# Gathered rows reach VectorE through an identity matmul and a PSUM bank, in a message-passing kernel on one Trainium2 core

## The chip, the core and the metric

The kernel runs on one core of a Trainium2 chip. Its engines are TensorE (PE, matmuls), VectorE (DVE), ScalarE (ACT), GpSimd (POOL) and SyncE (SP), each with its own instruction queue; they meet through semaphores. SBUF is the on-chip memory that all of them read, PSUM the one that matmuls write. The metric is the device time of one execution in microseconds (us); lower is better. A PE instruction in the trace is a weight load (PEld) and a matmul (PE); an f32 matmul stands there as two of each.

## The reference, cut to what matters

Four graph layers follow each other on 6250 nodes with 32 features and 200000 edges. Each gathers the source node's row for every edge, changes it, and sums it at the target node. The change touches the second layer, run for six steps, where each edge has a 32 x 32 matrix of its own, made from a 128-vector `eh`:

```python
eh = jax.nn.relu(e_feat @ en1_w.T + en1_b)
w_e = (eh @ en2_w.T + en2_b).reshape(-1, D, D)
for _ in range(STEPS):                                   # 6
    msg = jnp.einsum('ei,eio->eo', out[src], w_e)
    agg = jax.ops.segment_sum(msg, dst, num_segments=n_nodes) + conv_bias
    m = jax.nn.relu(agg)
    h = _gru_cell(m, h, gru_wih, gru_whh, gru_bih, gru_bhh)
    out = h
```

The other layers use a plain gather and sum: three steps in the first, one each in the third and the fourth.

## The kernel before, in words

At the start the edges are sorted into tiles of 128 slots, each tile with the edges of 16 neighbouring target nodes (the scatter stage, with GpSimd's indirect DMAs at L270, and VectorE's L166, L324 and L333 beside them). Then `eh` is computed once for all edges and kept in DRAM. After that every step is one call of `edge_pass`, followed by a short stage that adds the tiles' sums to their nodes. `edge_pass` is called eleven times: five times plain (`edge_matrices=False`, here called plain passes) and six times with `edge_matrices=True` (matrix passes).

A pass runs over 62 x 4 = 248 batches of eight tiles (1024 edges). The buffers of a batch are `xs`, `mask`, `eh`, `s` and `part`, four each (index `h`), and `spread`, `g`, `pj`, two each (`h % 2`). All five engines run the loop on their own; the order within an engine is the one written, and semaphores link them. For batch n of a matrix pass:

- SyncE loads the indices (L625) and, when `outer` of batch n - 4 is done, the 512 KB of `eh` (L630).
- GpSimd gathers the eight tiles' rows into `xs[h]`, eight indirect DMAs (L611). Before that it waits for the indices, for `summed` and for `made` of batch n - 4, whose buffer it takes.
- VectorE makes the 0/1 mask of target nodes (L648), waits until the rows are there (`gathered`), and multiplies rows by mask into `spread`, 128 x 4096 numbers, one instruction (L660), which counts up `made`.
- TensorE runs four steps. `sum_rows` (L683) multiplies rows and mask, eight small matmuls, and counts up `summed`. `outer` (L694) multiplies `eh` by `spread`, eight matmuls of 512 columns into four banks. `group` (L705) applies `en2` to the copies of the banks, 32 matmuls of 128 columns. `fold` (L716, L717) puts both parts together.
- ScalarE copies each result out of PSUM (L749, L755, L762, L768) and stores the batch's sums.

The function `skewed` sets the order on TensorE and ScalarE. In the iteration of batch n TensorE does `sum_rows` and `outer` of n, then `group` of n - 1, then `fold` of n - 2.

Of the kernel before, what the change touches and what calls it, by code (L numbers as in the profile page):

```python
# [31 lines left out]
P = 128  # L32
NODES, D, EDGES, K = 6250, 32, 200000, 128
EQ, ET = 125, 1600
NQ, NM = 98, 64
WN = 16
# [3 lines left out]
TC, L, BODIES = 8, 4, 62  # L40
# [39 lines left out]
def peeled(eng, count, ahead=1):  # L80

    yield from range(ahead)
    with eng.Fori(ahead, count) as i:
        yield i


def is_first(i):
    return isinstance(i, int) and i == 0
# [476 lines left out]
def edge_pass(nc, m, weight, after, edge_matrices=False):  # L565
# [8 lines left out]
    GT = 16 * TC  # L574
    with phase(nc, "idx_a", "idx_b", "idx_c", "idx_d", "gath_a", "gath_b", "gath_c", "gath_d",
               "eh_a", "eh_b", "eh_c", "eh_d", "st_a", "st_b", "st_c", "st_d", "masked", "made", "summed",
               "g_done", "g_sb", "s_sb", "grouped", "pj_sb", "folded", "out_sb", "held_sp", "held_pool") as (
            block, *sems):
        idx_in, gathered, eh_in, stored = sems[0:4], sems[4:8], sems[8:12], sems[12:16]
        masked, made, summed, g_done, g_sb, s_sb, grouped, pj_sb, folded, out_sb, held_sp, held_pool = sems[16:28]  # L580

        def skewed(eng, first, second, third):


            for i in peeled(eng, BODIES, ahead=2):
                for h in range(L):
                    for f in first:
                        f(i, i * L + h, h)
                    for f, lag in ((second, 1), (third, 2)):
                        if h >= lag:  # L590
                            f(i, i * L + h - lag, h - lag)
                        elif not is_first(i):
                            f(i - 1, i * L + h - lag, h - lag + L)
            n = BODIES * L
            second(BODIES - 1, n - 1, L - 1)
            third(BODIES - 1, n - 2, L - 2)
            third(BODIES - 1, n - 1, L - 1)

        @block.gpsimd
        def _(pool):  # L600
# [31 lines left out]
        @block.vector  # L632
        def _(dve):
            V = nc.vector
            if edge_matrices:
                dve.sem_inc(made, L)

            def meta(n, word):
                return m.meta_t[:, bass.ds(n * TC * 3, TC * 3)].rearrange("s (t r) -> s t r", r=3)[:, :, word]

            with dve.Fori(0, BODIES) as i:
                for h in range(L):
                    n = i * L + h

                    dve.wait_ge(summed, n + 1)
                    if edge_matrices:
                        dve.wait_ge(made, n + 1)
                    V.tensor_tensor(m.mask[h], meta(n, 0).unsqueeze(2).broadcast_to([P, TC, WN]),  # L648
                                    m.node1[:, :].unsqueeze(1).broadcast_to([P, TC, WN]),
                                    ALU.is_equal).then_inc(masked, 1)  # L650
                    if weight is not None:
                        dve.wait_ge(masked, n * 2 + 1)
                        V.tensor_tensor(m.mask[h], m.mask[h], meta(n, weight).unsqueeze(2).broadcast_to([P, TC, WN]),
                                        ALU.mult).then_inc(masked, 1)
                    if edge_matrices:
                        dve.wait_ge(masked, n + 1)
                        dve.wait_ge(gathered[h], i * GT + GT)

                        dve.wait_ge(g_done, (n - 1 + L) * TC)
                        V.tensor_tensor(  # L660
                            m.spread[h % 2],
                            m.xs[h].rearrange("s (t i) -> s t i", i=D).unsqueeze(3).broadcast_to([P, TC, D, WN]),
                            m.mask[h].unsqueeze(2).broadcast_to([P, TC, D, WN]), ALU.mult).then_inc(made, 1)

        @block.tensor
        def _(pe):
            mm = nc.tensor.matmul
            pe.sem_inc(summed, L)
            pe.sem_inc(folded, L)
            if edge_matrices:  # L670
                pe.sem_inc(grouped, 2)
                pe.sem_inc(g_done, L * TC)

            def sum_rows(i, n, h):

                pe.wait_ge(gathered[h], i * GT + GT)
                pe.wait_ge(masked, n * per + per)

                pe.wait_ge(s_sb, n * 4 + 1)
                for t in range(TC):  # L680

                    a, j = t // 4, t % 4
                    s = mm(m.ps_s[D * j:D * (j + 1), a * WN:(a + 1) * WN], m.xs[h][:, t * D:(t + 1) * D],  # L683
                           m.mask[h][:, t, :], start=True, stop=True)
                s.then_inc(summed, 1)
# [11 lines left out]
            def group(i, n, h):  # L697

                pe.wait_ge(g_sb, n * TC + TC + 4)

                pe.wait_ge(pj_sb, n + 1)
                out = m.ps_pj[h % 2]
                for d in range(D // 4):
                    for j in range(4):
                        last = mm(out[D * j:D * (j + 1), :], m.en2[:, 4 * d + j, :],  # L705
                                  m.g[h % 2][:, 4 * d + j, :, :], start=(d == 0), stop=(d == D // 4 - 1))
                last.then_inc(grouped, 1)
# [11 lines left out]
            def project(i, n, h):  # L719
                pe.wait_ge(s_sb, n * 4 + 5)  # L720

                pe.wait_ge(out_sb, n + 1)
                mm(m.ps_out, m.s[h], after, start=True, stop=True).then_inc(folded, 1)  # L723

            if edge_matrices:
                skewed(pe, (sum_rows, outer), group, fold)
            else:
                for i in peeled(pe, BODIES):
                    for h in range(L):
                        sum_rows(i, i * L + h, h)  # L730
                        project(i, i * L + h, h)

        @block.scalar
        def _(act):
            copy = ACT.Copy
# [22 lines left out]
            def copy_groups(i, n, h):  # L758
                act.wait_ge(grouped, n + 3)

                act.wait_ge(folded, n - 1 + L)
                nc.scalar.activation(m.pj[h % 2], m.ps_pj[h % 2], copy).then_inc(pj_sb, 1)  # L762

            def store(i, n, h):
                act.wait_ge(folded, n + 1 + L)
# [4 lines left out]
                act.dma_start(m.part_dram[bass.ds(n * TC * WN, TC * WN), :], m.part[h]).then_inc(stored[h], 16)  # L770

            if edge_matrices:
                skewed(act, (copy_sums, copy_outer), copy_groups, store)
            else:
                for i in peeled(act, BODIES):
                    for h in range(L):
                        copy_sums(i, i * L + h, h)
                        store(i, i * L + h, h)
# [352 lines left out]
def build(nc, x, src, dst, attr, weight, w, out):  # L1131
    m = Mem()
    with ExitStack() as whole:
# [17 lines left out]
        banks4, banks_s, banks_p = psum("banks4", 4), psum("banks_s", 2), psum("banks_p", 2)  # L1151
        m.ps_g = banks4
        m.agg = [banks4[0:NQ, c, :] for c in range(NC)]
        m.ps_s = banks_s[:, 0, 0:2 * WN]
        m.ps_out = banks_s[:, 1, 0:D]
        m.ps_s2 = [banks_s[:, h, :] for h in range(2)]
        m.ps_pj = [banks_p[:, h, 0:TC * WN] for h in range(2)]
        m.ps_p2 = [banks_p[0:NQ, h, :] for h in range(2)]
        m.ps_count = banks_s[0:HI, 0, 0:LO]
        m.ps_src = banks_s[0:NQ, 1, 0:NM]  # L1160
# [131 lines left out]
```

## Time and profile before

| what | value |
|---|---|
| median of 3 runs | 40124.41 us |
| lowest and highest | 40104.85 and 40146.25 us |
| span of the profiled execution | 40019.8 us |
| PE busy | 21840.8 us (55%) |
| DVE busy | 10074.7 us (25%) |
| ACT busy | 10559.0 us (26%) |
| POOL busy | 27666.8 us (69%) |

The span runs from the first to the last instruction; the median is of executions timed apart. The matrix passes lie between about 12700 and 33700 us. A row that groups instructions by line gives their count, the busy time, the mean of one in ns, and the idle time of the engine just before them with what ended it; "issue" there means that the profile shows nothing that the engine waited for, and "remote" that the semaphore's update has no instruction in the trace. A timeline row gives start, duration, engine, line and, in brackets, the idle time before. Matmul ends are modelled.

### The profile page before, as it was taken

How to read it: one execution, taken by the hardware profiler on the slowest of the kernel's cores; microseconds unless marked ns; L12 is line 12 of the kernel's file. 1: busy time of each engine (PE TensorE's matmuls, PEld its weight loads, DVE VectorE, ACT ScalarE, POOL GpSimd, SP SyncE). 2: the span in 40 equal slices, each digit the busy share in tenths (PEclk: the TensorE clock that was granted, in tenths of full speed). 3: DMA queues.
4: the chain of work that ended last, by engine and by line, in shares of the span. 5: the costliest groups of instructions: out<-in, count | busy, mean ns of one | idle time of the engine just before them, and what ended most of it. 6: DMA issues, size and time to landing. Idle time of an engine off the chain costs nothing. (4 is left out here: it accounts for less than half of the span.)

```text
span 40019.8 us, 556697 instructions
## 1 busy us (share of the span) xinstructions
PE 21840.8 (55%) x186744; PEld 11923.6 (30%) x186744; DVE 10074.7 (25%) x12934; ACT 10559.0 (26%) x28384; POOL 27666.8 (69%) x23430
## 2 busy tenths in 40 slices
PE   5554001001003888888888888888888887001001
PEld 3332000000001444444444444444444443000000
DVE  7653000000001333333333333333333332000000
ACT  0013000000001444344344434434443443000000
POOL 6852665665665888688688868868886886665665
PEclk8777555555556888888888888989888898555555
DMA  2123113013014224222422422242233224014014
GB/s 59 23 72 120 13 13 16 13 13 16 13 13 28 50 50 49 48 50 50 47 51 50 49 47 50 50 46 51 50 49 47 50 50 40 13 13 16 13 13 16
DMA packets 2058095, 1520.62 MB, mean 38 GB/s; under 512 B 1419487, under 2 KB 1801927, under 8 KB 2054464
## 3 DMA queue, kind: packets, MB, share of 16 engines
q0 software_dynamic: 749568, 390.42, 15.5%
q1 hardware_dynamic: 878380, 953.21, 8.3%
q10 hardware_dynamic: 430032, 175.29, 1.6%
q8 instruction: 92, 1.51, 0.0%
q14 instruction: 23, 0.19, 0.0%
HBM read 1250.48 MB, written 253.52 MB: 38 GB/s over the span
## 5 line engine op out<-in xcount | busy, mean ns | idle before, releaser
L611 POOL DMA_INDIRECT sb_xs<-node_rows,sb_idx x21824 | 25681.4, 1177 | 11491.8 <-issue 6500.5
L694 PE MATMUL banks<-sb_spread,sb_eh_sb 128*128 128x512 f32 x23808 | 12087.8, 666 | 96.6 <-issue 65.1
L660 DVE TENSOR_TENSOR sb_spread<-sb_xs,sb_mask 128x4096 f32<-128x4096 f32 x1488 | 6589.6, 4428 | 13268.1 <-DMA sb_xs<-node_rows,sb_idx 7549.3
L755 ACT ACTIVATE sb_g<-banks 128x512 f32<-128x512 f32 x11904 | 7025.6, 597 | 3513.6 <-PE banks L694 1788.5
L694 PEld LDWEIGHTS banks<-sb_spread,sb_eh_sb 128*128 128x128 f32 x23808 | 4967.1, 215 | 6047.8 <-issue 5548.1
L723 PE MATMUL banks_s<-sb_fold,sb_s 128*128 128x32 f32 x1984 | 625.5, 409 | 10113.9 <-ACT sb_s L749 7365.9
L705 PE MATMUL banks_p<-sb_g,sb_en 128*32 128x128 f32 x95232 | 4221.2, 283 | 2547.0 <-issue 2530.5
L749 ACT ACTIVATE sb_s<-banks_s 32x32 f32<-32x32 f32 x10912 | 2055.9, 188 | 13265.4 <-remote 8544.4
L705 PEld LDWEIGHTS banks_p<-sb_g,sb_en 128*32 128x32 f32 x95232 | 2952.9, 112 | 4484.5 <-issue 3983.3
L648 DVE TENSOR_TENSOR sb_mask<-sb_meta_t,sb_node 128x128 f32<-128x128 f32 x2728 | 784.2, 288 | 13736.2 <-remote 9527.7
L723 PEld LDWEIGHTS banks_s<-sb_fold,sb_s 128*128 128x128 f32 x1984 | 496.9, 311 | 10215.2 <-issue 10037.0
L270 POOL DMA_INDIRECT slots<-sb_rows,sb_slot_u x1600 | 1984.7, 1240 | 700.7 <-issue 693.4
L762 ACT ACTIVATE sb_pj<-banks_p 128x128 f32<-128x128 f32 x1488 | 413.1, 278 | 5754.0 <-PE banks_p L705 5721.6
L683 PE MATMUL banks_s<-sb_mask,sb_xs 128*32 128x16 f32 x43648 | 1047.6, 209 | 1170.8 <-DMA sb_xs<-node_rows,sb_idx 1146.0
L723 PE MATMUL banks_s<-sb_w,sb_s 128*128 128x32 f32 x496 | 157.5, 411 | 2542.7 <-ACT sb_s L749 2003.1
L768 ACT ACTIVATE sb_part<-banks_s 128x32 f32<-128x32 f32 x2728 | 539.5, 198 | 2633.9 <-remote 883.2
L683 PEld LDWEIGHTS banks_s<-sb_mask,sb_xs 128*32 128x32 f32 x43648 | 765.1, 136 | 1358.6 <-issue 784.4
L367 PE MATMUL banks<-sb_ring,sb_others 125*125 125x400 bf16 x1600 | 718.7, 449 | 606.5 <-DVE sb_slot_f L333 559.7
L333 DVE CUSTOM_DVE_ANT_0 sb_junk<-sb_ring,banks 125x400 bf16<-125x400 bf16 x1600 | 902.7, 564 | 284.3 <-PE banks L371 249.7
L723 PEld LDWEIGHTS banks_s<-sb_w,sb_s 128*128 128x128 f32 x496 | 124.1, 311 | 2569.3 <-ACT sb_s L749 2023.3
L801 PE MATMUL banks<-sb_spread,sb_owner 124*98 124x512 f32 x1408 | 628.1, 609 | 230.9 <-DMA sb_spread<-parts 230.9
L490 ACT ACT_TABLE_LOAD x1 | 1.3, 1283 | 2746.6 <-PEq L450 2746.6
(183 smaller groups left out, 9776.3 us busy)
## 6 DMA issues: line engine op xcount, KB each, us to landing
sb_eh_sb<-eh SPq DMA_DIRECT2D x1488, 512.0 KB
sb_xs<-node_rows,sb_idx POOLq DMA_INDIRECT x21824
eh<-sb_eh_sb ACTq DMA_DIRECT2D x248, 512.0 KB, 3.3
sb_idx<-sb_src_t SPq DMA_DIRECT2D x2728, 4.0 KB
parts<-sb_part ACTq DMA_DIRECT2D x2728, 16.0 KB
sb_spread<-parts SPq DMA_DIRECT2D x44, 992.0 KB
slots<-sb_zeros SPq DMA_DIRECT2D x16, 2294.0 KB, 45.8
sb_rowin<-slots SPq DMA_DIRECT2D x248, 148.0 KB, 3.3
```

The costliest lines, as they stand in the source:

```text
L270: nc.gpsimd.indirect_dma_start(m.slots, bass.IndirectOffsetOnAxis(ap=m.slot_u[h][:, t:t + 1], axis=0), m.rows[h][:, t, :], None).then_inc( ...
L333: V.tensor_tensor_reduce(out=m.junk[t % 2], in0=m.ring[(h * ST + t) % 8], in1=m.ps_rank[t % 2], scale=1.0, scalar=0.0, op0=ALU.mult, op1=A ...
L367: mm(now, m.others[0:EQ, 0:EQ], m.ring[(r + 6) % 8], start=False, stop=False, skip_group_check=True)
L611: nc.gpsimd.indirect_dma_start(m.xs[h][:, t * D:(t + 1) * D], None, m.node_dram, bass.IndirectOffsetOnAxis(ap=m.idx[h][:, t:t + 1], axis=0 ...
L648: V.tensor_tensor(m.mask[h], meta(n, 0).unsqueeze(2).broadcast_to([P, TC, WN]), m.node1[:, :].unsqueeze(1).broadcast_to([P, TC, WN]), ALU. ...
L660: V.tensor_tensor(m.spread[h % 2], m.xs[h].rearrange("s (t i) -> s t i", i=D).unsqueeze(3).broadcast_to([P, TC, D, WN]), m.mask[h].unsquee ...
L683: s = mm(m.ps_s[D * j:D * (j + 1), a * WN:(a + 1) * WN], m.xs[h][:, t * D:(t + 1) * D], m.mask[h][:, t, :], start=True, stop=True)
L694: mm(m.ps_g[:, t % 4, :], m.eh[h][:, t * K:(t + 1) * K], m.spread[h % 2][:, t, :, :], start=True, stop=True).then_inc(g_done, 1)
L705: last = mm(out[D * j:D * (j + 1), :], m.en2[:, 4 * d + j, :], m.g[h % 2][:, 4 * d + j, :, :], start=(d == 0), stop=(d == D // 4 - 1))
L723: mm(m.ps_out, m.s[h], after, start=True, stop=True).then_inc(folded, 1)
L749: nc.scalar.activation(m.s_diag[h][rows, :, j, :], m.ps_s[rows, :].rearrange("i (a n) -> i a n", n=WN), copy).then_inc(s_sb, 1)
L755: nc.scalar.activation(m.g[h % 2][:, :, t, :], m.ps_g[:, t % 4, :].rearrange("k (i n) -> k i n", n=WN), copy).then_inc(g_sb, 1)
```

## The change

TensorE gets a new step, `lift`: an identity matmul that brings the batch's gathered rows, 128 x 256, into the PSUM bank `xs_ps`. VectorE's product L660 reads this bank and no longer `xs[h]`. `lift` waits for the gathered rows and until the product of the batch before has read the bank. The bank is the second of `banks_p`, so `ps_pj`, which had both in turn, keeps one, and `group` waits for the copy of the batch just before. `sum_rows` and `outer` run one batch behind `lift`, `group` two and `fold` three. The plain passes are built as before.

```diff
         masked, made, summed, g_done, g_sb, s_sb, grouped, pj_sb, folded, out_sb, held_sp, held_pool = sems[16:28]
+        lifted = sems[28]
-        def skewed(eng, first, second, third):
+        def skewed(eng, *steps):
             for i in peeled(eng, BODIES, ahead=2):
                 for h in range(L):
-                    for f in first:
-                        f(i, i * L + h, h)
-                    for f, lag in ((second, 1), (third, 2)):
+                    for f, lag in steps:
...
-                        dve.wait_ge(gathered[h], i * GT + GT)
+                        dve.wait_ge(lifted, n + 1)
...
-                            m.xs[h].rearrange("s (t i) -> s t i", i=D).unsqueeze(3).broadcast_to([P, TC, D, WN]),
+                            m.xs_ps.rearrange("s (t i) -> s t i", i=D).unsqueeze(3).broadcast_to([P, TC, D, WN]),
...
+            def lift(i, n, h):
+                pe.wait_ge(gathered[h], i * GT + GT)
+                pe.wait_ge(made, n + L)
+                mm(m.xs_ps, m.ident[:, :], m.xs[h], start=True, stop=True).then_inc(lifted, 1)
...
-                pe.wait_ge(pj_sb, n + 1)
-                out = m.ps_pj[h % 2]
+                pe.wait_ge(pj_sb, n + 2)
+                out = m.ps_pj
...
-                skewed(pe, (sum_rows, outer), group, fold)
+                skewed(pe, (lift, 0), (sum_rows, 1), (outer, 1), (group, 2), (fold, 3))
...
-                nc.scalar.activation(m.pj[h % 2], m.ps_pj[h % 2], copy).then_inc(pj_sb, 1)
+                nc.scalar.activation(m.pj[h % 2], m.ps_pj, copy).then_inc(pj_sb, 1)
...
-                skewed(act, (copy_sums, copy_outer), copy_groups, store)
+                skewed(act, (copy_sums, 0), (copy_outer, 0), (copy_groups, 1), (store, 2))
...
+        m.xs_ps = banks_p[:, 1, 0:TC * D]
-        m.ps_pj = [banks_p[:, h, 0:TC * WN] for h in range(2)]
+        m.ps_pj = banks_p[:, 0, 0:TC * WN]
```

TensorE's queue before, the fourth batch of the matrix pass's loop body. Here `xs3`, `mask3` and `eh_sb3` are this batch's buffers, `pj1` and `s1` those of the batch two earlier, `banks4` the four banks of `outer`; a REGISTER_ALU or ISA row computes a semaphore's value or waits:

```order
L677 REGISTER_ALU
L679 ISA
L683 MATMUL banks_s<-sb_mask3,sb_xs3 32x16 x8
L690 REGISTER_ALU
L693 ISA
L694 MATMUL banks4<-sb_spread,sb_eh_sb3 128x512
...
L699 REGISTER_ALU
L705 MATMUL banks_p<-sb_g,sb_en2 32x128 x32
L712 REGISTER_ALU
L716 MATMUL banks_s<-sb_fold,sb_pj1 128x32
L717 MATMUL banks_s<-sb_en2_b,sb_s1 128x32
```

The same place now; the lines of the steps are five higher:

```order
L676 REGISTER_ALU
L677 MATMUL banks_p<-sb_xs3,sb_ident 128x256
L682 REGISTER_ALU
L684 ISA
L688 MATMUL banks_s<-sb_mask2,sb_xs2 32x16 x8
L698 ISA
L699 MATMUL banks4<-sb_spread,sb_eh_sb2 128x512
...
L704 REGISTER_ALU
L710 MATMUL banks_p<-sb_g,sb_en2 32x128 x32
L717 REGISTER_ALU
L721 MATMUL banks_s<-sb_fold,sb_pj0 128x32
L722 MATMUL banks_s<-sb_en2_b,sb_s0 128x32
```

At the head stands the lift of batch 3, and the other steps work on the buffers of one batch earlier than before.

VectorE's queue before, the last two batches of the loop body (`sb_meta_t` and `sb_node1` make the mask):

```order
L660 TENSOR_TENSOR sb_spread<-sb_xs2,sb_mask2 128x4096
L648 ISA
L648 TENSOR_TENSOR sb_mask3<-sb_meta_t,sb_node1 128x128
L659 ISA
L660 TENSOR_TENSOR sb_spread<-sb_xs3,sb_mask3 128x4096
```

And now:

```order
L659 TENSOR_TENSOR sb_spread<-banks_p,sb_mask2 128x4096
L647 ISA
L647 TENSOR_TENSOR sb_mask3<-sb_meta_t,sb_node1 128x128
L658 ISA
L659 TENSOR_TENSOR sb_spread<-banks_p,sb_mask3 128x4096
```

The order on VectorE is the same; the product's first operand is now the PSUM bank.

## Rows read from the trace of the kernel before

**Rows 1.** Instructions grouped by line, one matrix pass (16262 to 19610 us)

```profile
L611 POOL DMA_INDIRECT sb_xs<-node_rows,sb_idx x1976 | 2711.8, 1372 | 618.6 <-issue 598.7 <-PE banks_s L683 12.5 <-DMA sb_idx<-sb_src_t 7.5
...
L660 DVE TENSOR_TENSOR sb_spread<-sb_xs,sb_mask 128x4096 f32<-128x4096 f32 x248 | 1098.3, 4429 | 2210.3 <-DMA sb_xs<-node_rows,sb_idx 1197.4 <-PE banks L694 601.7 <-issue 374.9
```

**Rows 2.** The page's costliest groups, whole execution: the matmuls of `group`

```profile
L705 PE MATMUL banks_p<-sb_g,sb_en 128*32 128x128 f32 x95232 | 4221.2, 283 | 2547.0 <-issue 2530.5
```

**Rows 3.** Timeline of a matrix pass (start, duration, engine, line), all engines

```profile
20012.25 1.55 PE L705 MATMUL banks_p<-sb_g,sb_en 128*32 128x128 f32 x35
...
20013.14 0.94 POOL L611 DMA_INDIRECT sb_xs<-node_rows,sb_idx  x1 [0.30 <-issue]
20013.22 4.43 DVE L660 TENSOR_TENSOR sb_spread<-sb_xs,sb_mask 128x4096 f32<-128x4096 f32 x1 [8.48 <-DMA sb_xs<-node_rows,sb_idx]
...
20014.26 0.28 PE L705 MATMUL banks_p<-sb_g,sb_en 128*32 128x128 f32 x1 [0.47 <-issue]
20014.39 4.07 POOL L611 DMA_INDIRECT sb_xs<-node_rows,sb_idx  x1 [0.30 <-issue]
...
20016.37 1.63 PE L705 MATMUL banks_p<-sb_g,sb_en 128*32 128x128 f32 x27 [0.43 <-issue]
...
20018.76 0.94 POOL L611 DMA_INDIRECT sb_xs<-node_rows,sb_idx  x1 [0.31 <-issue]
...
20018.92 0.42 PE L683 MATMUL banks_s<-sb_mask,sb_xs 128*32 128x16 f32 x16
```

**Rows 4.** Timelines of PE and DVE near a matrix pass's end, one `group`

```profile
16022.18 1.50 PE L705 MATMUL banks_p<-sb_g,sb_en 128*32 128x128 f32 x43
16024.73 0.41 PE L705 MATMUL banks_p<-sb_g,sb_en 128*32 128x128 f32 x3 [1.05 <-issue]
...
16027.57 0.66 PE L705 MATMUL banks_p<-sb_g,sb_en 128*32 128x128 f32 x4 [0.99 <-issue]
...
16027.96 4.42 DVE L660 TENSOR_TENSOR sb_spread<-sb_xs,sb_mask 128x4096 f32<-128x4096 f32 x1 [9.23 <-DMA sb_xs<-node_rows,sb_idx]
```

**Rows 5.** Timelines of POOL and PE at the same pass's very end

```profile
16068.28 0.94 POOL L611 DMA_INDIRECT sb_xs<-node_rows,sb_idx  x1 [0.30 <-issue]
...
16079.68 1.95 PE L705 MATMUL banks_p<-sb_g,sb_en 128*32 128x128 f32 x64
...
16082.37 7.13 PE L694 MATMUL banks<-sb_spread,sb_eh_sb 128*128 128x512 f32 x16
16089.44 1.95 PE L705 MATMUL banks_p<-sb_g,sb_en 128*32 128x128 f32 x64
```

**Rows 6.** Timelines of PE, POOL and ACT in a plain pass

```profile
9007.61 0.42 PE L683 MATMUL banks_s<-sb_mask,sb_xs 128*32 128x16 f32 x16
...
9021.94 0.94 POOL L611 DMA_INDIRECT sb_xs<-node_rows,sb_idx  x1 [0.30 <-issue]
...
9027.26 0.83 ACT L749 ACTIVATE sb_s<-banks_s 32x32 f32<-32x32 f32 x4 [16.03 <-remote]
...
9028.01 0.94 POOL L611 DMA_INDIRECT sb_xs<-node_rows,sb_idx  x1 [5.12 <-remote]
```

**Rows 7.** Timeline of the scatter stage, POOL and DVE

```profile
2203.29 1.19 POOL L270 DMA_INDIRECT slots<-sb_rows,sb_slot_u  x1 [0.30 <-issue]
2203.48 0.57 DVE L333 CUSTOM_DVE_ANT_0 sb_junk<-sb_ring,banks 125x400 bf16<-125x400 bf16 x1
...
2204.06 1.78 DVE L166 TENSOR_TENSOR sb_hot_shi<-sb_shi,sb_iota 125x1568 bf16<-125x1568 f32 x1
2204.78 2.11 POOL L270 DMA_INDIRECT slots<-sb_rows,sb_slot_u  x1 [0.30 <-issue]
```

**Rows 8.** Instructions grouped by line, whole execution: a product with a PSUM operand

```profile
L1020 DVE TENSOR_TENSOR sb_g<-banks_p,sb_gate_b 98x512 f32<-98x512 f32 x96 | 66.4, 691 | 155.3 <-PE banks_p L1055 155.3
```

**Rows 9.** Timeline of a matrix pass: from `sum_rows` to the copy that waits for it

```profile
20031.12 0.32 PE L683 MATMUL banks_s<-sb_mask,sb_xs 128*32 128x16 f32 x16
...
20032.12 0.83 ACT L749 ACTIVATE sb_s<-banks_s 32x32 f32<-32x32 f32 x4 [0.70 <-PE banks_s L683]
```

More of the change, by code:

```diff
@@ L576, in edge_pass @@
                "eh_a", "eh_b", "eh_c", "eh_d", "st_a", "st_b", "st_c", "st_d", "masked", "made", "summed",
-               "g_done", "g_sb", "s_sb", "grouped", "pj_sb", "folded", "out_sb", "held_sp", "held_pool") as (
+               "g_done", "g_sb", "s_sb", "grouped", "pj_sb", "folded", "out_sb", "held_sp", "held_pool", "lifted") as (
             block, *sems):
@@ L593, in skewed @@
                             f(i - 1, i * L + h - lag, h - lag + L)
[L594 to L597, printed above, removed]
+            for late in range(max(lag for _, lag in steps)):
+                for f, lag in steps:
+                    if lag > late:
+                        h = L + late - lag
+                        f(BODIES - 1, (BODIES - 1) * L + h, h)
         @block.gpsimd
```

## The prediction

> **What bounds the kernel now.** I read the grouped rows of one matrix pass first. The spread product (L660) runs once per batch, 248 times in 3348 us [rows 1], so a batch takes 13.5 us. Next to it the gathers (L611): 1976 of them, mean 1.37 us, and of the 618.6 us that GpSimd idled in the pass 598.7 are "issue", the 0.30 us between two gathers [rows 1]. GpSimd waits for nobody, so it sets the pace: eight gathers of 0.94 + 0.30 = 1.25 us would be 10.0 us, and the other 3.5 us are one gather in eight that lasts 4 us and more. The timeline shows which: VectorE starts L660 at 20013.22, the gather that starts at 20014.39 lasts 4.07 us and ends 0.8 us after L660 does [rows 3]. The gather already under way at 20013.22 is not touched.
>
> The second thing to see is TensorE. The page charges 2530.5 us to the "issue" gaps of L705, the 64 short matmuls of `group` [rows 2]. In the timeline they have a shape: 35 matmuls go at once, then one at a time, and the last 27 together from 20016.37, which is 3.2 us after the last undisturbed gather began (20013.14) and while the next one is locked out [rows 3]. Where no L660 runs, the gaps are there too: from 16022.18 to 16027.96 54 of the 64 go out, 43 of them at once and then 11 in four steps (the first, of 3, and the last, of 4, stand there), which is 2.2 per us over the last 4.9 us [rows 4]. When the pass's last gather has gone (16068.28), the gaps are gone: 64 matmuls in 1.95 us, and a whole batch of TensorE in 9.76 us (16079.68 to 16089.44) [rows 5]. In the plain passes the same shows in another form: L683 stands at 9007.61, but ScalarE, which waits for its last matmul, goes on only at 9027.26, 5.3 us after the last gather began (9021.94) [rows 6]. So **TensorE gets its bursts through when the gathers pause**, and in the matrix passes the pause is what L660's lock gives it.
>
> **The change, part by part.**
>
> *The lock.* After the change L660 has one operand in PSUM. The scatter stage has both forms beside indirect DMAs of GpSimd: with a PSUM operand (L333, 0.57 us) the DMA that began at 2203.29 keeps its 1.19 us; with both operands in SBUF (L166, 1.78 us) the one that began at 2204.78 takes 2.11 us [rows 7]. I take it that all eight gathers will last 0.94 us: 8 x 1.25 = 10.0 us a batch, a removal of 3.5 us. The Trainium skill, page "SBUF — State Buffer", section "Who interferes with whom", says that two SBUF inputs contend with a GpSimd instruction that reads SBUF, and with one SBUF input they do not; but the same section infers that `tensor_tensor` does not stall the writing of descriptors. By that inference the lock would not be there and the change would give GpSimd nothing; the 4.07 us gather contradicts it, so I go by the row.
>
> *The lift.* One matmul more per batch, 128 x 256 in f32. L694 moves 512 columns in two instructions, 16 of them in 7.13 us, so 0.45 us each [rows 5]; 256 columns make 2 x 0.22 = 0.45 us, at half clock 0.9. It lies in TensorE's own row, which has no wait in front of L694 that could hide it.
>
> *L660 itself.* The nearest row with a PSUM operand is L1020, 691 ns for 512 elements [rows 8]; its fixed part included, that is 1.35 ns per element, an upper bound of 5.5 us against 4.43 now. I take 4.4. It now starts when `lift` is done, at the head of TensorE's iteration, and has the whole of `outer` of the batch before (7.1 us) as cover. Price zero; without that cover it would be 4.4 to 5.5 us a batch. The wait of `lift` for `made` is of the same kind: queued behind it are all of TensorE's instructions, but the product that it asks for ended some 10 us before.
>
> *The shift by one batch.* `sum_rows(n)` now runs an iteration after `lift(n)`, so a gather into a buffer is released one iteration later: GpSimd may be three batches ahead, not four. As long as GpSimd is slower that costs nothing. `ps_pj` has one buffer for two; `group(n)` waits for a copy made in the iteration before (0.28 us long), price zero. ScalarE's order is unchanged, and SyncE's loads of `eh` and `idx` follow `outer` as before and have more than 5 us. Prologue and epilogue grow by one step, some 10 us in each of six passes at most.
>
> *What is late next.* With 10.0 us a batch GpSimd is faster than TensorE (9.76 + 0.45 = 10.2 us at best), runs its three batches ahead, and from then on waits for `sum_rows`. Then one cycle closes, and I lay it out from the start of `lift`: lift 0.45; from L683 to the ScalarE step that it releases 1.0 (20031.12 to 20032.12) [rows 9]; from such a release to the first gather 0.75 (9027.26 to 9028.01) [rows 6]; seven steps of 1.25 to the eighth gather, 8.75. Meanwhile TensorE has done `outer` at about 8 us and put out the first 38 or so of `group`; the other 26 trickle at 2.2 per us. The rest is free 3.2 us after that last gather [rows 3]. By then some 10 more have trickled out; 16 of 27 in 1.63 us is 0.97 us, and from there to the end of `fold` 0.92 (20018.92 less 20016.37 less 1.63) [rows 3], together 1.9. Sum: 0.45 + 1.0 + 0.75 + 8.75 + 3.2 + 1.9 = **16.05 us a batch**, against 13.5. The cycle holds itself: TensorE cannot finish before the gathers pause, and the gathers of the next batch start only when TensorE has gone round.
>
> With 6 x 248 = 1488 batches: 1488 x 2.55 = 3790 us more. The profiled execution's span is 40019.8 us, the median of the runs 40124.4, 105 us above; the plain passes and the set-up are not touched, so I add to the median: **43,910 us**.
>
> Bounds of its terms: the pause that frees TensorE was 5.3 us in the plain pass and 3.2 in the matrix pass; nearest is the matrix pass, since its 8 gathers between pauses are the same. A shorter one, and a shorter tail of 1.5 us at full clock, by 1.2 us together give 14.85 us a batch, 42,130 us. With 5.3 us and the tail of 2.5 us it is 18.75 us, 47,940 us; at half clock a little more.
>
> **Rivals.**
>
> *A, faster: TensorE's gaps don't come from the gathers but from L660's lock, or don't outlast the change.* For it: they end while L660 runs, and most lie inside it [rows 3]. Against it: the stretch without L660 [rows 4] and the plain passes, which have no L660 [rows 6]. Then TensorE bounds at 10.2 us and GpSimd at 10.0; with small waits 10.3 us, 1488 x 3.2 = 4760 us less: 35,360 us. It decides from a trickle of over about 8 per us, where `group` is out before 13.5 us. The Trainium skill's page "SBUF — State Buffer" has in the section "Who interferes with whom" the sentence "PE and ACT never wait on anyone"; taken at its word it is this rival, and the 19.7 us between L683 and its follower in the plain pass do not agree with it.
>
> *B, slower, but little: the trickle is faster than I read.* With 2.2 per us doubled, 26 matmuls take 5.9 us, and TensorE's row is 0.45 + 0.32 + 7.13 + 0.95 + 5.9 + 0.8 = 15.6 us; only with 3 to 4 times the rate does it come to 13.6 to 14.8: 40,270 to 42,060 us.
>
> *C: the lock stays.* Then L660, now tied to the head of the iteration, holds the gathers back at their start and not in `group`: the cycle grows by the rest of the lock, about 2.5 us, to 18.5 us, 47,560 us. [Rows 7] speak against it.
>
> *D: no difference.* It takes a balance of the 3.5 us won and the pause lost, within 0.05 us a batch.
>
> **Chances.** The cycle as laid out 0.66, B 0.10, C 0.03, D 0.03, A and what lies between it and 13.4 us a batch 0.18. The forecast is the first case's. The range takes in B and the cycle up to 18.4 us: 40,700 to 47,500, which leaves out A, D and the tails, a little over 0.2. A measurement of this kernel can tell 0.2% from no change, 80 us. Faster by more 0.18, within 0.03, slower 0.79.
>
> **What would show it.** Every gather at 0.94 us shows the lock gone; one of 4 us shows C. GpSimd should now wait once per batch, for `summed`, 5 to 6 us, and TensorE should show gaps in `group` of 4 to 5 us ending about 3 us after the eighth gather. L660 in one pass should stand 248 times in about 3980 us. The lift should be two instructions of 0.2 to 0.45 us. If `group` goes out in 2 us while gathers run, the cycle is wrong, and the time is A's.

## The result and the profile after

The changed kernel takes 42,753.2 us (median of 4 runs, 42,724.4 to 42,796.5), the kernel before on the same chip 40,114.6 us (40,102.8 to 40,146.3): a ratio of 1.0661, 95% interval 1.0648 to 1.0674. That is slower, by 2639 us; the forecast was slower by 3795. The profiled execution has a span of 42,722.6 us.

The first view is the grouped rows of one matrix pass of the changed kernel, 16680 to 20510 us (line, engine, operation, tiles, count | busy us, mean ns | idle before, releasers). They answer to [rows 1].

```profile
L610 POOL DMA_INDIRECT sb_xs<-node_rows,sb_idx x1982 | 1871.7, 944 | 1919.4 <-PE banks_s L688 1249.7 <-issue 559.4 <-DMA sb_idx<-sb_src_t 106.4
...
L659 DVE TENSOR_TENSOR sb_spread<-banks_p,sb_mask 128x4096 f32<-128x4096 f32 x248 | 1097.2, 4424 | 2677.8 <-PE banks_p L677 2618.6 <-remote 40.9 <-issue 18.2
...
L677 PE MATMUL banks_p<-sb_xs,sb_ident 128*128 128x256 f32 x496 | 253.6, 608 | 49.5 <-DMA sb_xs<-node_rows,sb_idx 48.5 <-issue 1.0
```

The gathers fell from a mean of 1372 ns to 944 ns: no gather is held any more. But GpSimd, which waited for nobody, now idles 1250 us of the pass for L688, the last matmul of `sum_rows`, 5.0 us per batch. From the first to the last product of a pass a batch takes 15.35 to 15.41 us in the six passes, against 13.49 to 13.55 before. The means, 15.38 and 13.53, differ by 1.85: 1488 x 1.85 = 2753 us; the two spans differ by 2703. A smaller wait, 106 us of the pass or 0.4 us per batch, is for the index load.

The page's costliest groups have the other half; they answer to [rows 2].

```profile
L710 PE MATMUL banks_p<-sb_g,sb_en 128*32 128x128 f32 x95232 | 4718.1, 288 | 3003.6 <-issue 2982.8
```

TensorE's gaps in `group` have grown from 2531 to 2983 us. The timeline shows one cycle. The columns are start, duration, engine, line, and in brackets the idle time before with its releaser.

```profile
20009.80 1.20 PE L677 MATMUL banks_p<-sb_xs,sb_ident 128*128 128x256 f32 x2
...
20010.94 0.42 PE L688 MATMUL banks_s<-sb_mask,sb_xs 128*32 128x16 f32 x16
20011.22 4.42 DVE L659 TENSOR_TENSOR sb_spread<-banks_p,sb_mask 128x4096 f32<-128x4096 f32 x1 [12.37 <-PE banks_p L677]
...
20012.19 0.94 POOL L610 DMA_INDIRECT sb_xs<-node_rows,sb_idx  x1 [5.76 <-PE banks_s L688]
...
20019.37 1.57 PE L710 MATMUL banks_p<-sb_g,sb_en 128*32 128x128 f32 x40
...
20020.93 0.95 POOL L610 DMA_INDIRECT sb_xs<-node_rows,sb_idx  x1 [0.30 <-issue]
...
20021.99 0.38 PE L710 MATMUL banks_p<-sb_g,sb_en 128*32 128x128 f32 x2 [1.05 <-issue]
20023.51 1.52 PE L710 MATMUL banks_p<-sb_g,sb_en 128*32 128x128 f32 x22 [1.14 <-issue]
...
20025.83 1.20 PE L677 MATMUL banks_p<-sb_xs,sb_ident 128*128 128x256 f32 x2
...
20028.23 0.94 POOL L610 DMA_INDIRECT sb_xs<-node_rows,sb_idx  x1 [6.35 <-PE banks_s L688]
```

`lift`, `sum_rows`, the first gather 2.4 us after the start of `lift`; seven steps of 1.25 us; 40 instructions of `group` at once and then two; the last 22 at once, 2.6 us after the eighth gather began (the release, as this text calls it); `fold`, and round again. This is the forecast's cycle. The one shown is long, 16.03 us. The means of its terms over some 1450 batches (counted from the trace) are 2.25 from `lift` to the first gather (forecast 2.2), 8.87 for the gathers (8.75; in one batch of twelve the second gather comes 1.5 us late), 2.58 from the start of the last gather to the release (3.2), 1.65 from there to the next `lift` (1.9). The sum is 15.35 us (16.05).

### The profile page after: what moved, and what is told of

The parts are those of the page before. It is cut to its first block and busy times, and to the rows that moved or that the text cites. A ratio compares the mean times of both kernels' runs of the same rounds, so it can differ in the third digit from the quotient of the medians.

```text
span 42722.6 us, 564868 instructions
## 1 busy us (share of the span) xinstructions
PE 24032.6 (56%) x189720; PEld 12856.9 (30%) x189720; DVE 10059.9 (24%) x12934; ACT 10642.7 (25%) x28384; POOL 22605.6 (53%) x23430
## 5 line engine op out<-in xcount | busy, mean ns | idle before, releaser
L610 POOL DMA_INDIRECT sb_xs<-node_rows,sb_idx x21824 | 20619.2, 945 | 19256.1 <-PE banks_s L688 7505.9
L699 PE MATMUL banks<-sb_spread,sb_eh_sb 128*128 128x512 f32 x23808 | 12319.7, 676 | 125.6 <-ACT sb_g L760 98.3
L659 DVE TENSOR_TENSOR sb_spread<-banks_p,sb_mask 128x4096 f32<-128x4096 f32 x1488 | 6583.3, 4424 | 16023.0 <-PE banks_p L677 15703.8
L699 PEld LDWEIGHTS banks<-sb_spread,sb_eh_sb 128*128 128x128 f32 x23808 | 5067.6, 220 | 6213.6 <-issue 5565.6
L710 PE MATMUL banks_p<-sb_g,sb_en 128*32 128x128 f32 x95232 | 4718.1, 288 | 3003.6 <-issue 2982.8
L710 PEld LDWEIGHTS banks_p<-sb_g,sb_en 128*32 128x32 f32 x95232 | 3071.5, 113 | 5278.5 <-issue 4781.2
L688 PE MATMUL banks_s<-sb_mask,sb_xs 128*32 128x16 f32 x43648 | 1098.6, 214 | 1045.7 <-DMA sb_xs<-node_rows,sb_idx 1010.4
L677 PE MATMUL banks_p<-sb_xs,sb_ident 128*128 128x256 f32 x2976 | 1500.8, 600 | 281.4 <-DMA sb_xs<-node_rows,sb_idx 275.8
L688 PEld LDWEIGHTS banks_s<-sb_mask,sb_xs 128*32 128x32 f32 x43648 | 809.5, 142 | 1959.3 <-issue 1673.3
L721 PE MATMUL banks_s<-sb_fold,sb_pj 128*128 128x32 f32 x2976 | 769.8, 346 | 6.1 <-issue 3.9
```

The costliest lines, as they stand in the source:

```text
L610: nc.gpsimd.indirect_dma_start(m.xs[h][:, t * D:(t + 1) * D], None, m.node_dram, bass.IndirectOffsetOnAxis(ap=m.idx[h][:, t:t + 1], axis=0 ...
L659: V.tensor_tensor(m.spread[h % 2], m.xs_ps.rearrange("s (t i) -> s t i", i=D).unsqueeze(3).broadcast_to([P, TC, D, WN]), m.mask[h].unsquee ...
L677: mm(m.xs_ps, m.ident[:, :], m.xs[h], start=True, stop=True).then_inc(lifted, 1)
L699: mm(m.ps_g[:, t % 4, :], m.eh[h][:, t * K:(t + 1) * K], m.spread[h % 2][:, t, :, :], start=True, stop=True).then_inc(g_done, 1)
```

## The experiments

All times in one table first; each ratio is against the kernel before, run on the same chip as its kernel. The last column is the mean time per batch in the matrix passes.

| kernel | us | ratio, 95% interval | us per batch |
|---|---|---|---|
| changed kernel | 42,753 | 1.0661 (1.0648 to 1.0674) | 15.4 |
| later stages one batch late, no lift, product from SBUF | 39,984 | 1.0003 (0.9991 to 1.0014) | 13.5 |
| lift kept, product from SBUF | 47,366 | 1.1850 (1.1816 to 1.1884) | 18.5 |
| 4 gathers of 8 | 35,329 | 0.8839 (0.8813 to 0.8864) | 10.4 |
| 6 gathers of 8 | 37,535 | 0.9380 (0.9365 to 0.9396) | 11.9 |
| 16 matmuls of `group` of 32 | 39,980 | 0.9965 (0.9949 to 0.9981) | 13.5 |
| `sum_rows` behind `group` | 41,346 | 1.0344 (1.0314 to 1.0374) | 14.5 |
| gathers wait for the end of `group` | 40,301 | 1.0044 (1.0025 to 1.0064) | 13.7 |
| gathers wait for its 24th matmul | 39,986 | 0.9963 (0.9947 to 0.9978) | 13.5 |
| gathers wait for its 16th matmul | 43,291 | 1.0810 (1.0791 to 1.0828) | 16.0 |
| two trains of four gathers | 39,936 | 0.9981 (0.9971 to 0.9991) | 13.5 |
| `sum_rows` with `lift` | 44,030 | 1.0972 (1.0940 to 1.1004) | 16.2 |
| the same, ScalarE's copies moved too | 46,673 | 1.1667 (1.1647 to 1.1686) | 18.0 |

### The parts of the change alone

The shift by a batch and the single `ps_pj`, without the lift:

```diff
-                skewed(pe, (lift, 0), (sum_rows, 1), (outer, 1), (group, 2), (fold, 3))
+                skewed(pe, (sum_rows, 1), (outer, 1), (group, 2), (fold, 3))
-                        dve.wait_ge(lifted, n + 1)
+                        dve.wait_ge(gathered[h], i * GT + GT)
-                            m.xs_ps.rearrange(
+                            m.xs[h].rearrange(
```

> The changed kernel without the lift: sum_rows, outer, group and fold run one batch later and ps_pj has one buffer, but the product reads the gathered rows in SBUF, as before. Theory (the lost lock is the cause: while VectorE's product holds GpSimd back, TensorE's burst of short matmuls gets through): the lock is there again, 13.5 us a batch, 39,900 to 40,400 us. Rival (the shift by one batch or the single buffer costs the time): about 15.4 us a batch, near 42,700 us.

1.0003: while the hold paces GpSimd, the shift and the buffer cost nothing, as the forecast had priced them. Whether the shorter lead costs something once the hold is gone is taken up below. Next the lift with all its waits, but the product reads the rows from SBUF:

```diff
-                            m.xs_ps.rearrange("s (t i) -> s t i", i=D)
+                            m.xs[h].rearrange("s (t i) -> s t i", i=D)
```

> The changed kernel with the lift and all waits, but the product reads SBUF and not the PSUM bank. Theory: gathers are locked out again, but at the head of TensorE's iteration, where no burst waits; the first gather of eight is held until the product ends, the pause that group needs comes behind the eighth all the same, so the cycle grows by about 3.2 us to 18.6 us a batch: 46,500 to 48,000 us. Rival (any lock helps, wherever it lies): 13.5 to 15 us a batch, under 42,300 us. Rival (the PSUM bank as operand is what costs): near 40,800 us.

47,366 us. The operand in PSUM is thus worth some 4700 us to the kernel as it is now ordered (1.1850 against 1.0661, each against the kernel before). The timeline of this kernel shows how the hold reappears, at the first gather and not in `group`:

```profile
20013.32 4.43 DVE L659 TENSOR_TENSOR sb_spread<-sb_xs,sb_mask 128x4096 f32<-128x4096 f32 x1 [14.01 <-PE banks_p L677]
...
20014.31 4.25 POOL L610 DMA_INDIRECT sb_xs<-node_rows,sb_idx  x1 [5.62 <-PE banks_s L688]
...
20018.86 0.95 POOL L610 DMA_INDIRECT sb_xs<-node_rows,sb_idx  x1 [0.30 <-issue]
```

So the two effects of the change are separate: it takes the hold away (3.4 us a batch, eight times 1372 less 944 ns), and it moves the place at which GpSimd is let go, which costs more than that.

### Do the gathers hold TensorE up?

```diff
+    TG = TC // 2 if edge_matrices else TC
-    GT = 16 * TC
+    GT = 16 * TG
-                    for t in range(TC):
+                    for t in range(TG):
```

> The changed kernel with only four of a batch's eight gathers in the matrix passes; the other four tiles keep old rows. Theory (each gather stands in the closed cycle with 1.25 us): 15.4 - 4 x 1.25 = 10.4 us a batch, at TensorE's own bound of 10.2: 35,200 to 36,200 us. Rival (TensorE's gaps in group have nothing to do with gathers): the gaps stay, 15 us a batch, near 42,500 us.

35,329 us, and the grouped rows of a matrix pass (15460 to 18070 us) have the gaps gone: 8.4 us of "issue" where the changed kernel had 490.9.

```profile
L711 PE MATMUL banks_p<-sb_g,sb_en 128*32 128x128 f32 x15872 | 495.2, 274 | 8.6 <-issue 8.4
```

Nothing of TensorE's work was touched, so the gaps come from the gathers. (The run doesn't separate GpSimd's issuing of them from the transfers that they start.) With six of eight (the same edit, `3 * TC // 4`):

> The changed kernel with 6 of the 8 gathers of each batch in the matrix passes (two of the eight blocks of rows are not fetched anew; all arithmetic stays). Theory: gathers stand in the cycle one behind the other, so each that is left out takes 1.25 us: 15.4 - 2.5 = 12.9 us per batch, 42,750 - 1984 x 1.25 x 4 / ... = in all 1488 batches x 2.5 us less: 39,050 us (38,500 to 39,500). Moreover, if the matmuls that get out at 2.1 per us while gathers run are missing from those 2.5 us (5 of them), these have to follow in the burst, 0.1 us: no more. Rival (the hold-up is not tied to the gathers' number but comes in a fixed length once TensorE has sent about 40 matmuls): the time falls by less than half of that, 41,000 us or more. Rival (below a number of gathers the burst covers the whole group and the gaps vanish at once, as with four): 10.4 to 11.5 us, 35,300 to 37,000 us.

37,535 us: below the 38,500 that I gave, above the rival's 37,000; neither hit. Two gathers less took off 3.5 us a batch, not 2.5. Its own terms, counted as above, are 2.00, 6.24, 2.24 and 1.38, so beside the 2.6 us of gathers there is 0.3 in the release and 0.5 in TensorE's stretch between the release and the next gather. The windows of the two kernels show what differs there (length, busy us and counts of PE, PE's loads, DVE, ACT, POOL, then the granted clock). First the changed kernel, from the release past `sum_rows`:

```profile
20023.40:20028.20 4.80, 4.69 (x45) 3.23 (x45) 0.96 (x1) 1.08 (x6) 0.00 (x0) 0.52 0.05 5
```

then the kernel with six gathers, where the same work runs from 20023.78:

```profile
20023.40:20028.20 4.80, 4.36 (x51) 2.64 (x51) 2.22 (x1) 1.93 (x8) 1.03 (x2) 1.00 0.28 97
```

In the changed kernel TensorE comes out of its trickle (the few matmuls that go out between burst and release) at 0.52 of its clock, near the lower of its two levels (1.2 and 2.4 GHz), and the two instructions of the lift take 1.20 us; with six gathers the clock is 1.00 and they take 0.68. This holds beyond the rows shown: `lift` runs at the lower level in 69% of the changed kernel's batches, in 7% with six gathers and in 1% with four (counted from the traces). The trickle costs twice: in the waiting, and in the clock of what follows.

### Is it `group`?

```diff
-                for d in range(D // 4):
+                for d in range(D // 8):
...
-start=(d == 0), stop=(d == D // 4 - 1))
+start=(d == 0), stop=(d == D // 8 - 1))
```

> The changed kernel with 16 of group's 32 matmuls in the matrix passes (the trace shows two of each, so 32 and not 64); the other half of the sum is left out. Theory (some 38 go out at once, what is beyond waits for a pause of the gathers): 32 stay under that, no gap is left, and the gathers bound at 10.0 to 10.8 us a batch: 34,700 to 36,300 us. Rival (what was left out saves its own time only): 15.4 - 1.0 = 14.4 us, near 41,100 us.

A miss for theory and rival: 13.5 us, where I wanted 10.0 to 10.8. The timeline shows that the halt moved instead of going away:

```profile
20010.79 1.08 PE L710 MATMUL banks_p<-sb_g,sb_en 128*32 128x128 f32 x32
...
20011.77 0.95 POOL L610 DMA_INDIRECT sb_xs<-node_rows,sb_idx  x1 [0.31 <-issue]
...
20012.27 0.46 PE L677 MATMUL banks_p<-sb_xs,sb_ident 128*128 128x256 f32 x1
...
20013.18 0.38 PE L677 MATMUL banks_p<-sb_xs,sb_ident 128*128 128x256 f32 x1 [0.44 <-issue]
20014.63 0.40 PE L688 MATMUL banks_s<-sb_mask,sb_xs 128*32 128x16 f32 x16 [1.08 <-issue]
```

All 32 instructions of `group` go at once, four of `fold` and one of `lift` with them, 37 in all, and then TensorE stands in `lift`, until 2.9 us after the last gather began. What is held is not `group` but whatever comes after some 40 short instructions. `sum_rows` lies behind that point, so the gathers still wait for it, 3.2 us in this cycle, and halving the work gained only 1.9 us a batch. It isn't their only wait: over a pass GpSimd idles 356 us for `sum_rows` and 449 us for the index load, which comes up again below.

### Where GpSimd is let go

If the cycle is gathers, release, and what TensorE has to do before it lets GpSimd go, the last part can be shortened without touching any work. First by order, `sum_rows` directly behind `group`:

```diff
-                skewed(pe, (lift, 0), (sum_rows, 1), (outer, 1), (group, 2), (fold, 3))
+                skewed(pe, (sum_rows, 1), (fold, 3), (lift, 0), (outer, 1), (group, 2))
```

> The changed kernel with TensorE's steps in another order: sum_rows, fold, lift, outer, group. Sum_rows now stands right behind group, so fold and lift leave the closed cycle of gathers and TensorE. Theory: 1.76 (sum_rows to the first gather) + 8.74 + 2.57 + 0.75 = 13.8 us a batch, 40,100 to 40,900 us. Rival (TensorE's total work and gaps set the time, not this cycle): no change, 42,700 us.

41,346 us: the right direction, half the size. GpSimd now waits more for another partner, the index load (628 us of a pass, against 441 us for `sum_rows`), here 8.9 us:

```profile
20005.57 1.04 POOL L610 DMA_INDIRECT sb_xs<-node_rows,sb_idx  x1 [8.91 <-DMA sb_idx<-sb_src_t]
...
20008.64 0.49 SPq L624 DMA_DIRECT2D sb_idx<-sb_src_t  x1
...
20018.10 0.94 POOL L610 DMA_INDIRECT sb_xs<-node_rows,sb_idx  x1 [2.75 <-PE banks_s L688]
```

SyncE loads the indices only behind its wait for `outer`, and that had been hidden by the long wait for `sum_rows`. Then by GpSimd's wait, first for the whole of an older `group` (the counter `grouped` starts four higher to match; those two lines are not shown):

```diff
+                        pool.wait_ge(grouped, n + 2)
```

> The changed kernel, where GpSimd also waits, before a batch's gathers, until group of the same TensorE iteration is done (no step is moved). Fold, lift and sum_rows then run beside the first gathers. Theory: 0.75 + 0.3 to the first gather, 8.74 for eight, 2.57 to the release, 0.75 for the rest of group = 13.1 us a batch, 39,200 to 39,800 us, 1 to 2% under the kernel before. Rival (with gathers running from the head of the iteration sum_rows and outer are held back as well): 14 us or more, over 40,700 us.

40,301 us, 13.7 us a batch, between the two. The added wait takes lead away from GpSimd, but it sets the phase: the gathers start when TensorE has `group` behind it, not ahead of it. Then for a point within it, with a semaphore of its own:

```diff
+                        pool.wait_ge(flowing, n + 2)
...
+                    if d == 5:
+                        last.then_inc(flowing, 1)
```

> As the kernel with the gate at group, but GpSimd is let go by the 24th of group's 32 matmuls. Theory: the last eight and the latency behind them leave the cycle, 12.5 to 13.0 us a batch, 38,300 to 39,200 us. Rival (the gathers that start then stop the last matmuls of group again): slower than the gate at the end of group, over 39,800 us.

39,986 us, 0.4% less than the kernel before (0.2 to 0.5%), but short of the 38,300 to 39,200 expected. The time is in the rival's range; its mechanism isn't what the rows show, since the gathers start at 20016.62, when `group` is out. Its timeline:

```profile
20012.13 0.94 POOL L611 DMA_INDIRECT sb_xs<-node_rows,sb_idx  x1 [0.30 <-issue]
20013.24 1.29 PE L712 MATMUL banks_p<-sb_g,sb_en 128*32 128x128 f32 x27
20014.92 1.34 PE L712 MATMUL banks_p<-sb_g,sb_en 128*32 128x128 f32 x37 [0.40 <-issue]
...
20016.62 0.95 POOL L611 DMA_INDIRECT sb_xs<-node_rows,sb_idx  x1 [3.55 <-PE banks_p L712]
...
20017.28 0.32 PE L690 MATMUL banks_s<-sb_mask,sb_xs 128*32 128x16 f32 x16
20017.33 0.34 ACTq L779 DMA_DIRECT2D parts<-sb_part  x1
...
20019.60 0.82 ACT L758 ACTIVATE sb_s<-banks_s 32x32 f32<-32x32 f32 x4 [2.45 <-remote]
```

The gathers idle only 3.55 us. Two things stand in the trace where the rest may have gone; no run prices either. The burst is now partly spent on `lift`, `sum_rows` and `outer`, which itself shows gaps (197 us of "issue" from 16680 to 20200 us). And ScalarE starts the copy of the sums only 2.0 us after L690, where the changed kernel's came at once: ScalarE's own store to DRAM (L779) now goes out after the gathers have begun. One step further, at the 16th matmul (`d == 3`):

> As the kernel whose gathers were let go by the 24th of the 32 matmuls of group (39,986 us, 13.2 to 13.5 us per batch), but by the 16th. Theory: TensorE's matmuls come in a fixed rhythm (some 40 at once after a pause, then 2.1 per us until 2.6 us after the last gather began), and the place of the gate in its row does not enter the length of the cycle as long as nothing else stalls: 8.75 us of gathers + 2.6 to the release + the matmuls between the release and the gate, about 21, in 1.9 us = 13.25 us per batch, 38,900 to 40,000 us. Rival: the earlier gate spends more of the burst on outer, which was seen with gaps in it, so that VectorE and ScalarE are late too: 14 us or more, over 41,000 us. Rival on the other side: the earlier start takes the idle 3.5 us of GpSimd away in part: 12.5 us, 37,900 us or less.

43,291 us: the first rival, and plainly.

```profile
20001.69 0.94 POOL L611 DMA_INDIRECT sb_xs<-node_rows,sb_idx  x1 [10.88 <-PE banks_p L712]
...
20002.74 0.32 PE L690 MATMUL banks_s<-sb_mask,sb_xs 128*32 128x16 f32 x16
...
20002.81 0.34 ACTq L779 DMA_DIRECT2D parts<-sb_part  x1
...
20007.35 0.82 ACT L758 ACTIVATE sb_s<-banks_s 32x32 f32<-32x32 f32 x4 [4.74 <-remote]
```

`sum_rows` is out at 20003.1, ScalarE copies at 20007.35. Over the whole run (counted from the traces) the copy starts a median of 4.3 us after the end of `sum_rows`. In the other kernels whose store goes out among gathers it is 1.6 us (gate at the end of `group`), 2.0 us (24th matmul) and 3.5 us (the two trains below), and in the changed kernel, whose store mostly falls into the pause, 0.1 us. So the delay goes with the gathers, but not in a fixed amount. While the copy is late, the copies of `outer` behind it are late, TensorE's `outer` stops after its eight instructions, and the cycle goes to 16 us. Whether it is the store that holds ScalarE, or its other instructions are late like TensorE's, no run separates, since none took the store from in front of the copy.

The gathers in two halves, the first let go by the 16th matmul as above, the second by `sum_rows`:

```diff
+                        if edge_matrices and t == TC // 2:
+                            pool.wait_ge(summed, n + 2)
+                            hold(pool, held_pool)
```

> The gathers of a batch go in two trains of four: the first four are let go by the 16th matmul of group, the other four by the sum_rows behind it, so that TensorE has some 48 matmuls to send between one start and the next each time. With four gathers per batch the changed kernel showed no gaps at all. Theory (each train holds TensorE from when its burst of about 40 is spent until 2.6 us after the train's last gather began): half a cycle is 3.75 + 2.6 + 0.2 us, 13.1 us in all: 38,600 to 39,800 us, about as with one train. Rival (a short pause of the gathers already gives TensorE its burst back): 11.5 to 12.5 us, 36,300 to 38,300 us, faster than every version with eight gathers. Rival (a train's hold-up is about as long whatever its length, or the pause has to be long to give the burst back): 15 us or more, over 42,000 us.

39,936 us, 13.5 us a batch, a little over the theory's 38,600 to 39,800 and far from both rivals. The gathers need not be in one train, and the rival in which a short pause gives the burst back at once is out. The grouped rows of a pass (16225 to 19585 us) have `group` nearly free of gaps (70 us), and the time in ScalarE's late copy, 894 us:

```profile
L761 ACT ACTIVATE sb_s<-banks_s 32x32 f32<-32x32 f32 x992 | 186.9, 188 | 951.1 <-remote 894.2 <-PE banks_s L693 30.4 <-ACT sb_part L780 8.3
```

### The lead in batches

The change lets the gathers be three batches ahead, not four. A rival is that this lead, not the phase, is what was lost. `sum_rows` beside `lift` in the same batch gives it back:

```diff
-                skewed(pe, (lift, 0), (sum_rows, 1), (outer, 1), (group, 2), (fold, 3))
+                skewed(pe, (lift, 0), (sum_rows, 0), (outer, 1), (group, 2), (fold, 3))
```

> The changed kernel with sum_rows in the iteration of its own lift, as before the change, so that GpSimd is again four batches ahead. Theory (depth doesn't matter, since the cycle runs through one sum_rows per iteration at the same place): no change beyond 0.5%, 15.3 us a batch, 42,400 to 42,900 us. Rival (the lost batch of lead is what costs): 13.5 us, near 40,000 us.

Slower than the changed kernel, 44,030 us, where theory and rival were no change and 13.5 us a batch: both missed. `sum_rows` waits for ScalarE, whose copy of the sums stands behind its other copies of the iteration before, and GpSimd waits for the index load too (645 us, against 682 for `sum_rows`, from 16680 to 20510 us). With ScalarE's order moved too:

```diff
-                skewed(act, (copy_sums, 0), (copy_outer, 0), (copy_groups, 1), (store, 2))
+                skewed(act, (copy_sums, 0), (copy_outer, 1), (copy_groups, 2), (store, 3))
```

> The changed kernel with sum_rows in the same batch as lift (one batch earlier than now), and ScalarE's copies of outer, group and the store one batch later each, so that its copy of the sums comes first and sum_rows does not wait behind the copies of outer, as it did when TensorE's side alone was moved (44,030 us). It gives the gathers one more batch of lead. Theory (the gathers start when sum_rows is out, and that is when TensorE gets its burst; the lead in batches does not matter): as the changed kernel, 15.2 to 15.6 us per batch, 42,400 to 43,100 us. Rival (what the change lost is the lead that the gathers had over sum_rows, which now runs a batch later): near the kernel before, 13.5 us, 40,100 us or less. Third: the index load, which waits for outer on its queue, comes later than the gathers want it, as in two of the other kernels: 16 us or more, 43,700 us or more.

46,673 us, the third case. The wait for ScalarE is gone, but the grouped rows of a pass (17340 to 21800 us) have the gathers waiting for the index load:

```profile
L610 POOL DMA_INDIRECT sb_xs<-node_rows,sb_idx x1981 | 1869.3, 944 | 2548.0 <-DMA sb_idx<-sb_src_t 1872.2 <-issue 658.0 <-DVE sb_spread L659 17.8
```

The load for a batch is queued on SyncE behind a wait for the `outer` of five batches before that gather, and with `sum_rows` released early that load is the later of the two. So the lead was never given back in effect, and these two runs do not decide the rival by themselves. What speaks against it is the kernel that lets the gathers go by the 24th matmul of `group`: that point lies in the same iteration of TensorE as the changed kernel's gate, but behind `outer`, so its gathers have less lead, and it is 2770 us faster.

## Why the prediction was right, point by point

*Which way.* Slower, by the cycle that was laid out; 42,753 us is within the range, 1157 us under the forecast.

*The lock.* Right: all gathers at 944 ns (mean), and with the lift but two SBUF operands the 4.25 us gather is back. By the Trainium skill's page "SBUF — State Buffer", section "Who interferes with whom", two SBUF inputs contend and one does not, which agrees; its inference that `tensor_tensor` does not stall the writing of descriptors does not agree with that 4.25 us. The product itself kept its 4.42 us; the upper bound of 5.5 was not needed. By [rows 1] the hold was worth 3.4 us a batch, not 3.5.

*The lift.* 0.45 us forecast at full clock, 0.9 at half. The two instructions take 1.20 us in the cycle shown and 608 ns each in the grouped rows, and the clock is mostly low just there. From the start of `lift` to that of `sum_rows` the mean is 0.94 us, not 0.45; from there to the first gather it is 1.33, not 1.75, since GpSimd is let go by `sum_rows` itself and the forecast had taken the start of ScalarE's copy for that point. The two misses cancel, so that the 2.2 us of the forecast came true (2.25) in part by luck.

*The shift by a batch and the one `ps_pj`.* Priced at zero, measured 1.0003 with the hold in place.

*The release.* This is the term that was mis-sized most: 3.2 us, measured 2.58. [Rows 3] count it from the last undisturbed gather, at 20013.14, but a further one had begun at 20014.39 and was standing; counted from that one it would be 2.0, which is also the mean over the kernel before. The changed kernel has nothing behind its eighth gather, so neither count was the right one. The prediction's lower bound let it be shorter, together with a shorter tail. The tail itself was 1.65 and not 1.9. The two together are 0.87 us; less 0.05 at the start and 0.12 in the gathers that leaves 0.70 us a batch, 1040 of the 1157 us by which the forecast was over.

*The trickle.* The forecast read 2.2 per us off one long stretch and let some 10 matmuls out between burst and release. Counted over the changed kernel, 39 go at once, 4 trickle in the 3.2 us until the release, and 21 follow: 1.2 per us. The first 1.4 us or so after the burst bring nothing, then each further us brings 2.1 (a line through all batches). The forecast's rate is thus right for the long stretches alone. The error did little, because the release doesn't hang on the count. A slower trickle leaves rival B no room. (In B's sum 14.8 us belongs to 2.3 times the rate, not to 3.) *Rival A* said that the gaps don't come from the gathers, and the kernel with four gathers refutes that. Its price, TensorE without gaps, was right: 10.4 us a batch and 35,329 us there, against 10.3 and 35,360 in the forecast. *Rival C*'s condition is made true by the lift with two SBUF operands: 18.5 us and 47,366 us, against 18.5 and 47,560. Here too two misses cancel: the hold at the first gather added 3.1 us to the cycle, not 2.5, and the cycle was 0.7 us shorter than forecast.

*The claim about TensorE.* "TensorE gets its bursts through when the gathers pause" is borne out by the kernels with four and six gathers, and by the halt that moved on when `group` was halved. The reading of [rows 6] under it did not prove it: there ScalarE waits 16 us behind its own store, and a late ScalarE after a store among gathers is what the later gates showed, while TensorE was on time. That reading gave only the upper bound of 5.3 us. The Trainium skill's page "SBUF — State Buffer" has in the section "Who interferes with whom" the sentence "PE and ACT never wait on anyone". Taken beyond the ports of which that section speaks, it does not agree with the traces as they stand, for either engine: the gaps in `group` went with the number of gathers while TensorE's work stayed the same, and ScalarE's copy came up to 4.3 us late (median of a kernel). No run here shows a port as the cause.

*What stays open.* Why some 40 short instructions of TensorE go at once and then few while gathers run. SyncE may be held too: its index load follows its load of `eh` by 2.15 us in the cycle shown, and by 0.6 us in the kernel with six gathers. It could be the supply of instructions, or the recording of them. None of these kernels tells them apart.

## What to carry to other kernels

A stall on a fast partner can be the thing that lets a third engine work. Before removing it, ask who used the pause, and lay out the cycle that closes when the paused engine gets ahead: here 3.4 us a batch were won, and 5.0 us of waiting for `sum_rows` and 0.4 for the index load took their place.

When an engine that is ahead is let go by a step of the engine that it disturbs, the place of that step decides as much as the work: without a change in arithmetic the same kernel ran at 39,986, 40,301, 42,753 and 43,291 us by the wait that starts the gathers. The next suspect is then a queue that had been hidden (the index load, the store), so look at each one's order before moving a gate.

## What the runs showed of the hardware

- An indirect DMA of 128 rows costs GpSimd 0.944 us and 0.30 to the next, in all kernels; 4.3 to 4.5 us (means of the three kernels that have it) for the one that begins after VectorE's product on two SBUF operands has begun.
- While such DMAs are issued, TensorE's short matmuls go out some 40 at once and then 1.2 per us (4 in 3.2 us in the changed kernel; 2.1 per further us where it lasts longer), and are free on average 2.6 us after the last began, 2.2 us with six gathers, 2.7 us with `group` halved. With 32 instructions of `group` less the halt moved to the next step. With four gathers there was none.
- TensorE's clock was granted at 0.52 in the work behind such a trickle and at 1.00 behind a shorter one; the same lift took 1.20 and 0.68 us. Behind the trickle `lift` was at the lower level in 69% of the batches with eight gathers, in 7% with six. I had not put the clock into the price of removing a gather, which came to 1.75 us instead of 1.25 between eight and six.
- ScalarE's copy behind its own store began 1.6 to 4.3 us (medians of four kernels) after the step that it waits for when the store went out among gathers, and 0.1 us after it in the changed kernel, where the store mostly falls into their pause.
